# A graph and expert kernel: the residual sum moved from VectorE to POOL, and the LayerNorm scales written without a copy

## The chip, the core and the metric

The kernel runs on one core of a Trainium2 chip. The metric is the device time of one execution in microseconds; the kernel before takes 737.58 us in the median of three runs (737.19 to 738.8). TensorE is called PE in the profile, VectorE DVE, ScalarE ACT, GpSimd POOL, and SyncE, which issues most DMAs, SP.

## The reference

For each of 128 graphs with 128 nodes and 128 features (all fp32), a residual graph layer, and then a residual mixture of two out of eight experts on all 16384 tokens:

```python
# x, adj: [128, 128, 128]
ln = lambda x: (x - mean(x)) / sqrt(var(x) + 1e-5)
d = sum(adj, -1) ** -0.5
norm_adj = adj * d[:, :, None] * d[:, None, :]
x = x + relu(norm_adj @ (ln(x) @ W.T + b))          # graph layer
# expert layer, input t = ln(x)
logits = t @ Wr + br
top_p, top_idx = top_k(softmax(logits), 2)
xn = ln(t)                                          # a LayerNorm of the LayerNorm
y_e = gelu((xn * ln_g[e] + ln_b[e]) @ W1[e] + b1[e]) @ W2[e] + b2[e]
x = x + sum over the two experts of weight * y_e
```

Because the expert layer normalises twice, a token needs two factors from its variance v: `(v + EPS) ** -0.5` for the logits, and, for the experts' input, a factor whose radicand is `v + EPS * (v + EPS)`.

## The kernel before

All engines run their own instruction streams, written by hand, and meet by semaphores only. Nothing is reordered by a planner: the order in the source is the order on the engine, and a waiting instruction holds all that stands behind it on its engine.

**Graph stage** (to about 190 us). The 128 graphs are taken in 32 units of four (`GPU = 4`, `UNITS = 32`). The work on a unit is cut into stages 0 to 5 (`STAT1`, `XD`, `GNN`, `STAT2`, `TURN`, `LOGITS`); in step t an engine does stage s of unit t - s. `steps` writes the steps 0 to 11 out, runs the steps 12 to 29 in a loop of three rounds of six, in which counts of semaphores and sliced addresses are computed in registers, and writes the rest out again. Per step:

- SP loads `x_in` and `adj_in` of a unit (ring of six buffers), and stores x1 of the unit in stage TURN; each waits for `x1_ok`. From step 31 it also issues the four loads of experts' weights, behind the stores.
- VectorE (from L884): stage XD turns y1 into the scales `mr`, `dinv`, `xs`, `nms` (L891 to L898). STAT1 makes mean and variance of x (`bn_stats` L904, `bn_aggr` L911), the degrees (L909) and both radicands z1 (L914, L915). STAT2 adds x1 = x + relu (L921, 128x512 fp32), makes its statistics (L924), copies the former unit's two powers y2 and its mean into the table `scales` (L932, L934), makes mean and variance (L938) and from them both radicands z2, the second from the first (L941, L943, with a wait on `ve_ok` between them). LOGITS multiplies the router's product by the scale (L949).
- POOL (from L475): y1 = z1 ** -0.5 (L480) and y2 = z2 ** -0.5 (L485), each of 128x8. It also fills tables of constants in the steps 3 to 6 (`tables`) and makes the experts' high biases after step 2 (`high_biases`).
- ScalarE (from L579): x's normalised form `xd` (L585), copies out of PSUM (`adjT` L592, `x1T` L605, `aggT` L610) and relu (L598). From step 33 on it also splits the experts' weights (`halves`).
- TensorE (from L692): transposes of x1 (L698) and adj (L705), the router (L712), the GNN's product (L722) and the aggregation (L731); from step 34 on, products for the experts' weights (`products`).

**Routing** (to some 270 us) and the **expert stage** (155 tiles of 128 tokens, L833) follow. SP writes `scales` to the token rows in DRAM once the routing weights are in it (L372), from where the expert stage gathers them. The relation in time of the graph stage's last steps and the weights' preparation is a matter of one order on each engine.

The table `scales` is [128 partitions, 128 graphs, 5]: two powers, mean, two routing weights.

Of the kernel before, what the change touches and what calls it, by code (L numbers as in the profile page):

```python
# [8 lines left out]
ALU = mybir.AluOpType  # L9
# [3 lines left out]
P = 128  # L13
EPS = 1e-5
TINY = 1.2e-38
WSCALE = 64.0
GPU = 4
# [3 lines left out]
RING_A, RING_B = 6, 12  # L21
# [95 lines left out]
def gnn_moe(nc, x, adj, gnn_w, gnn_b, wr, br, ln_g, ln_b, w1, b1, w2, b2, out):  # L117
# [28 lines left out]
    with ExitStack() as ctx:  # L146
# [71 lines left out]
        with ExitStack() as a:  # L218
# [17 lines left out]
            z2 = sb("z2", [P, 2, 2 * GPU], where=a)  # L236
            y2 = sb("y2", [P, 2, 2 * GPU], where=a)
            dinv = sb("dinv", [P, RING_A, GPU], where=a)
# [30 lines left out]
        with ExitStack() as early:  # L269
# [29 lines left out]

        (stats1_ok, mv1_ok, stats2_ok, mv2_ok, ve_ok, z1_ok, y1_ok, z2_ok, y2_ok, adjT_ps, adjT_ok, dinv_ok, xs_ok, xd_ok,  # L300
         agg_ps, agg_ok, gnn_ps, relu_ok, x1_ok, scale_ok, x1T_ps, x1T_ok, lg_ps, lg_ok) = (sem("a_" + n) for n in (
             "stats1", "mv1", "stats2", "mv2", "ve", "z1", "y1", "z2", "y2", "adjT_ps", "adjT", "dinv", "xs", "xd",
             "agg_ps", "agg", "gnn_ps", "relu", "x1", "scale", "x1T_ps", "x1T", "lg_ps", "lg"))
# [34 lines left out]
        def _(sp):  # L338
# [29 lines left out]
            sp.dma_start(rows[TOKENS:TOKENS + 1, :], zero_row[:, :]).then_inc(pad_st, 16)  # L368

            sp.wait_ge(scale_ok, UNITS)  # L370
            sp.wait_ge(wab_ok, 1)
# [9 lines left out]
        def _(pool):  # L381
# [92 lines left out]

            def step(t):  # L475
                if t.active[STAT1]:
                    u, m, r = t.unit(STAT1)
                    ge(pool, z1_ok, u + 1)
                    ge(pool, xs_ok, u - 1)
                    pool.tensor_tensor(y1[:, r % 2], z1[:, r % 2], neg_half[:, 0:2 * GPU], ALU.pow).then_inc(y1_ok, 1)  # L480
                if t.active[STAT2]:
                    u, m, r = t.unit(STAT2)
                    ge(pool, z2_ok, u + 1)
                    ge(pool, scale_ok, u - 1)
                    pool.tensor_tensor(y2[:, r % 2], z2[:, r % 2], neg_half[:, 0:2 * GPU], ALU.pow).then_inc(y2_ok, 1)  # L485
                if isinstance(t.i, int) and t.unit(0)[0] == 2:
                    high_biases()
                if isinstance(t.i, int) and SEEDS <= t.unit(0)[0] < SEEDS + 4:
                    tables(t.unit(0)[0])
# [386 lines left out]
        def _(dve):  # L876
# [7 lines left out]
            def step(t):  # L884
# [31 lines left out]
                if t.active[STAT2]:  # L916
                    u, m, r = t.unit(STAT2)
                    ge(dve, relu_ok, u + 1)
                    ge(dve, rows_st[r], 16 * m)
                    ge(dve, x1T_ps, u - RING_A + 1)  # L920
                    dve.tensor_tensor(x1[:, r], x_in[:, r], relu[:, r % 2], ALU.add).then_inc(x1_ok, 1)  # L921
                    ge(dve, x1_ok, u + 1)
                    for c in range(GPU):
                        last = dve.bn_stats(stats2[:, r % 2, c], x1[:, r, c])  # L924
                    last.then_inc(stats2_ok, 1)
                    ge(dve, stats2_ok, u + 1)
                    ge(dve, scale_ok, u - 1)
                if t.active[TURN]:
                    u, m, r = t.unit(TURN)
                    ge(dve, y2_ok, u + 1)  # L930
                    units = scales[:, bass.ds(GPU * u, GPU), :]
                    dve.tensor_copy(units[:, :, 0:2].rearrange("p c n -> p n c"),  # L932
                                    y2[:, r % 2].rearrange("p (n c) -> p n c", c=GPU))
                    dve.tensor_copy(units[:, :, 2], mv2[:, r % 2, :, 0]).then_inc(scale_ok, 1)  # L934
                if t.active[STAT2]:
                    u, m, r = t.unit(STAT2)
                    for c in range(GPU):
                        last = dve.bn_aggr(mv2[:, r % 2, c], stats2[:, r % 2, c])  # L938
                    last.then_inc(mv2_ok, 1)
                    ge(dve, mv2_ok, u + 1)  # L940
                    dve.tensor_scalar(z2[:, r % 2, 0:GPU], mv2[:, r % 2, :, 1], EPS, None, ALU.add).then_inc(ve_ok, 1)  # L941
                    ge(dve, ve_ok, u + 1)
                    dve.scalar_tensor_tensor(z2[:, r % 2, GPU:], z2[:, r % 2, 0:GPU], EPS, mv2[:, r % 2, :, 1],  # L943
                                             ALU.mult, ALU.add).then_inc(z2_ok, 1)
                if t.active[LOGITS]:
                    u, m, r = t.unit(LOGITS)
                    ge(dve, lg_ps, u + 1)
                    ge(dve, scale_ok, u + 1)
                    dve.tensor_tensor(logits[:, bass.ds(GPU * u, GPU), :],  # L949
                                      bank[6 + r % 2][:, 0:GPU * LW].rearrange("p (c l) -> p c l", l=LW)[:, :, 0:E],  # L950
                                      scales[:, bass.ds(GPU * u, GPU), 0].unsqueeze(2).to_broadcast([P, GPU, E]),
                                      ALU.mult).then_inc(lg_ok, 1)
                if isinstance(t.i, int) and t.unit(0)[0] == 4:
# [254 lines left out]
```

## Time and profile before

| what | value |
|---|---|
| median of three runs | 737.58 us |
| the profiled execution, its own time | 736.74 us |
| its span (first to last instruction) | 735.0 us |
| busy over the span: PE, DVE, ACT, POOL | 644.2, 584.1, 531.0, 458.2 us |
| granted clock of TensorE, mean | 0.952 |

The busy time of a whole span says little here, because three stages with different limits follow each other. A timeline row gives start and length in microseconds from the span's start, the engine, the line of the kernel and the instruction; rows that end in a bracket tell how long the engine was idle before and who released it. An instruction's length includes its latency, so the next one may start before it ends: costs within a chain are therefore taken from start to start.

### The profile page before, as it was taken

The page shows a single profiled execution, that of the slowest core. Times are in us where ns is not written, and L with a number is a line of the kernel's source. Part 1 is how long each engine was busy: PE and PEld are TensorE (multiplying, and loading weights), DVE is VectorE, ACT ScalarE, POOL GpSimd, SP SyncE. Part 2 cuts the span into 40 slices and gives each one's busy share as a digit, 9 for nine tenths or more (in the row PEclk, how much of TensorE's full clock was granted, in tenths as well). Part 3 has the DMA queues.
Part 4 walks back from the last instruction along what each step waited for, and adds up shares of the span by engine and source line. Part 5 has one row for each costly group of instructions (what it writes and reads, how often), then busy time and mean ns, then how long its engine had stood idle before and what let it go on. Part 6 is the DMA issues. An engine that isn't in the chain of part 4 may idle for free.

```text
span 735.0 us, 25011 instructions
## 1 busy us (share of the span) xinstructions
PE 644.2 (88%) x9162; PEld 603.3 (82%) x9162; DVE 584.1 (79%) x1823; ACT 531.0 (72%) x947; POOL 458.2 (62%) x433
## 2 busy tenths in 40 slices
PE   3687777777865859999999999999999999999996
PEld 3676666667521639999999999999999999999996
DVE  4699999899778986777777777777777777777774
ACT  3787777777672937777777777777777777777773
POOL 6977666666302045767767767767767767767753
PEclk9899999999995559999999999999999999999999
DMA  4245545546606901111111111111111111112210
GB/s 149 87 130 147 155 131 149 151 128 176 211 0 9 8 18 36 49 48 46 47 48 46 48 47 45 45 44 49 47 44 48 48 44 48 48 47 47 39 18 2
DMA packets 55297, 50.13 MB, mean 68 GB/s; under 512 B 23824, under 2 KB 40358, under 8 KB 55190
## 3 DMA queue, kind: packets, MB, share of 16 engines
q1 hardware_dynamic: 44626, 29.63, 17.3%
q0 software_dynamic: 9920, 18.90, 10.6%
q8 instruction: 74, 1.21, 0.7%
q14 instruction: 33, 0.27, 0.1%
q10 hardware_dynamic: 644, 0.12, 0.1%
HBM read 31.57 MB, written 18.81 MB: 69 GB/s over the span
## 4 chain that ended last, share of the span: by engine, by line
PE 68%; DVE 3%; ACT 2%; issue 1%; DMA 1%; POOL 0%; POOLq 0%; DVEq 0%
PE banks L833 58%; PE banks L802 3%; PE banks L840 2%; PE banks L756 1%; PE banks L750 1%; PE banks L767 1%; DVE r_slot L1065 1%; DMA tile_row<-token_rows,list_i 1%; PE banks L712 0%; ACT graph_before L636 0%; ACT iota_q L634 0%; ACT hi_step L652 0%; PE banks L751 0%; ACT hid_h L675 0%; DVE onehot L1041 0%
## 5 line engine op out<-in xcount | busy, mean ns | idle before, releaser
L1180 DVE TENSOR_TENSOR hid_l<-banks,hid_h 128x1024 f16<-128x1024 f32 x155 | 189.8, 1225 | 93.9 <-ACT banks L677 93.9
L833 PE MATMUL banks<-xh,wts 128*128 128x128 f16 x2480 | 235.2, 220 | 2.2 <-DVE xl L1146 2.2
L675 ACT ACTIVATE hid_h<-banks 128x1024 f16<-128x1024 f32 x155 | 158.7, 1024 | 104.4 <-PE banks L833 104.4
L833 PE MATMUL banks<-wts,hid_h 128*128 x2480 | 233.0, 219 | 0.0
L833 PE MATMUL banks<-wts,hid_l 128*128 x1240 | 223.7, 219 | 0.0
L530 POOL DMA_INDIRECT out<-result,list_i x155 | 157.4, 1015 | 100.1 <-DVE result L1157 99.8
L833 PE MATMUL banks<-xl,wts 128*128 128x128 f16 x1240 | 217.7, 220 | 0.0
L522 POOL DMA_INDIRECT tile_row<-token_rows,list_i x155 | 160.5, 1036 | 83.9 <-issue 83.9
L833 PEld LDWEIGHTS banks<-xh,wts 128*128 x2480 | 198.5, 98 | 2.7 <-DVE xl L1146 2.7
L833 PEld LDWEIGHTS banks<-wts,hid_h 128*128 128x128 f16 x2480 | 190.6, 98 | 1.8
L677 ACT ACTIVATE banks<-banks 128x1024 f32<-128x1024 f32 x155 | 156.2, 1008 | 4.9
L833 PEld LDWEIGHTS banks<-xl,wts 128*128 x1240 | 122.0, 98 | 0.1
L833 PEld LDWEIGHTS banks<-wts,hid_l 128*128 128x128 f16 x1240 | 121.4, 98 | 0.0
L480 POOL TENSOR_TENSOR y<-z,neg_half 128x8 f32<-128x8 f32 x32 | 63.1, 1971 | 35.5 <-DVE z L915 35.3
L585 ACT ACTIVATE xd<-x_in,nms,xs 128x128 f32<-128x128 f32 x128 | 52.7, 482 | 39.9 <-DVE nms L898 39.9
L833 PE MATMUL banks<-wts,ones 128*128 x310 | 67.9, 219 | 1.2 <-DVE result L1157 1.2
L485 POOL TENSOR_TENSOR y<-z,neg_half 128x8 f32<-128x8 f32 x32 | 53.7, 1679 | 21.8 <-DVE z L943 21.8
L1157 DVE SCALAR_TENSOR_TENSOR result<-banks,tile_row,part 128x128 f32<-128x128 f32 x155 | 54.3, 350 | 5.4
L731 PE MATMUL banks<-adjT,xd 128*128 128x128 f32 x256 | 38.5, 295 | 19.6 <-ACT xd L585 19.6
L1164 DVE TENSOR_SCALAR xn<-tile_row 128x127 f32<-128x127 f32 x155 | 52.5, 339 | 2.1 <-DMA tile_row<-token_rows,list_i 2.0
L1153 DVE SCALAR_TENSOR_TENSOR part<-banks,tile_row 128x128 f32<-128x128 f32 x155 | 53.2, 343 | 1.2 <-PE banks L833 1.2
L731 PEld LDWEIGHTS banks<-adjT,xd 128*128 128x128 f32 x256 | 32.6, 199 | 25.5 <-ACT xd L585 25.5
(199 smaller groups left out, 915.2 us busy)
## 6 DMA issues: line engine op xcount, KB each, us to landing
x_in<-in_x SPq DMA_DIRECT2D x32, 256.0 KB, 3.0
adj_in<-in_adj SPq DMA_DIRECT2D x32, 256.0 KB, 3.4
token_rows<-x SPq DMA_DIRECT2D x32, 256.0 KB, 3.2
tile_row<-token_rows,list_i POOLq DMA_INDIRECT x155, 2.7
out<-result,list_i POOLq DMA_INDIRECT x155, 2.3
w_f<-in_w SPq DMA_DIRECT2D x2, 1024.0 KB, 6.5
token_rows<-scales SPq DMA_DIRECT2D x1, 256.0 KB, 21.6
gnn_w_in<-in_gnn_w ACTq DMA_DIRECT2D x1, 64.0 KB, 3.1
```

What stands on the lines that cost most here:

```text
L480: pool.tensor_tensor(y1[:, r % 2], z1[:, r % 2], neg_half[:, 0:2 * GPU], ALU.pow).then_inc(y1_ok, 1)
L485: pool.tensor_tensor(y2[:, r % 2], z2[:, r % 2], neg_half[:, 0:2 * GPU], ALU.pow).then_inc(y2_ok, 1)
L522: pool.indirect_dma_start(tile_row[:, r, :], None, rows[:, :], bass.IndirectOffsetOnAxis(ap=list_i[:, u:u + 1].bitcast(U32), axis=0), boun ...
L530: pool.indirect_dma_start(out_rows, bass.IndirectOffsetOnAxis(ap=list_i[:, u:u + 1].bitcast(U32), axis=0), result[:, r, :], None, bounds_c ...
L585: last = act.activation(xd[:, r % 2, c], x_in[:, r, c], ACT.Identity, bias=nms[:, r % 2, c:c + 1], scale=xs[:, r % 2, c:c + 1])
L675: act.activation(hid_h[:, u % 3], z, ACT.Gelu, scale=1.0 / WSCALE).then_inc(hh_ok, 1)
L677: act.activation(z, z, ACT.Gelu, scale=1.0 / WSCALE).then_inc(hid_ok, 1)
L731: last = pe.matmul(bank[2][:, c * P:(c + 1) * P], xd[:, r % 2, c], adjT[:, r % 3, c * P:(c + 1) * P], start=True, stop=True)
L833: last = pe.matmul(out, stationary, moving, start=start, stop=stop)
L1153: dve.scalar_tensor_tensor(part[:, u % 2], y_n[0], tile_row[:, r, D + 2:D + 3], tile_row[:, r, 0:D], ALU.mult, ALU.add).then_inc(part_ok, 1)
L1157: dve.scalar_tensor_tensor(result[:, r], y_n[1], tile_row[:, r, D + 3:D + 4], part[:, u % 2], ALU.mult, ALU.add).then_inc(res_ok, 1)
L1180: dve.tensor_tensor(hid_l[:, u % 3], z_u, hid_h[:, u % 3], ALU.subtract).then_inc(hl_ok, 1)
```

## The change

The sum x1 = x_in + relu (with its three waits) goes from VectorE to POOL, as POOL's first work in a step, ahead of both powers. POOL's second power writes its two results per graph straight into `scales`, with a stride of five floats; the tile `y2` and VectorE's copy L932 are gone. VectorE's second radicand is computed as v * (1 + EPS) + EPS * EPS from the variance, no longer from the first radicand, so the semaphore `ve_ok` and its wait go. VectorE's order changes too: the logits' product comes right after the statistics of x1, and the copy of the mean after `bn_aggr`, ahead of z2. The waits follow: `scale_ok` now counts the mean's copy only, `y2_ok` the powers.

```diff
--- before.py
+++ after.py
@@ -234,7 +234,6 @@
             z1 = sb("z1", [P, 2, 2 * GPU], where=a)
             y1 = sb("y1", [P, 2, 2 * GPU], where=a)
             z2 = sb("z2", [P, 2, 2 * GPU], where=a)
-            y2 = sb("y2", [P, 2, 2 * GPU], where=a)
             dinv = sb("dinv", [P, RING_A, GPU], where=a)
             xs = sb("xs", [P, 2, GPU], where=a)
             mr = sb("mr", [P, 2, GPU], where=a)
@@ -297,9 +296,9 @@
         prep_ps, prep_ok = sem("prep_ps"), sem("prep_ok")
 
 
-        (stats1_ok, mv1_ok, stats2_ok, mv2_ok, ve_ok, z1_ok, y1_ok, z2_ok, y2_ok, adjT_ps, adjT_ok, dinv_ok, xs_ok, xd_ok,
+        (stats1_ok, mv1_ok, stats2_ok, mv2_ok, z1_ok, y1_ok, z2_ok, y2_ok, adjT_ps, adjT_ok, dinv_ok, xs_ok, xd_ok,
          agg_ps, agg_ok, gnn_ps, relu_ok, x1_ok, scale_ok, x1T_ps, x1T_ok, lg_ps, lg_ok) = (sem("a_" + n) for n in (
-             "stats1", "mv1", "stats2", "mv2", "ve", "z1", "y1", "z2", "y2", "adjT_ps", "adjT", "dinv", "xs", "xd",
+             "stats1", "mv1", "stats2", "mv2", "z1", "y1", "z2", "y2", "adjT_ps", "adjT", "dinv", "xs", "xd",
              "agg_ps", "agg", "gnn_ps", "relu", "x1", "scale", "x1T_ps", "x1T", "lg_ps", "lg"))
 
         link, pool_link, gap_ok, exp_ok, share_ok, wab_ok, pairs_ok, count_ps, count_ok, total_ps, tiles_ok, tiles_ps = (
@@ -367,6 +366,7 @@
             sp.wait_ge(consts, CONSTS)
             sp.dma_start(rows[TOKENS:TOKENS + 1, :], zero_row[:, :]).then_inc(pad_st, 16)
 
+            sp.wait_ge(y2_ok, UNITS)
             sp.wait_ge(scale_ok, UNITS)
             sp.wait_ge(wab_ok, 1)
             sp.dma_start(rows_c[:, :, D:ROW], scales[:, :, 1:5]).then_inc(wab_st, 16)
@@ -473,6 +473,12 @@
                 pool.wait_ge(b2_ok, 2)
 
             def step(t):
+                if t.active[STAT2]:
+                    u, m, r = t.unit(STAT2)
+                    ge(pool, relu_ok, u + 1)
+                    ge(pool, rows_st[r], 16 * m)
+                    ge(pool, x1T_ps, u - RING_A + 1)
+                    pool.tensor_tensor(x1[:, r], x_in[:, r], relu[:, r % 2], ALU.add).then_inc(x1_ok, 1)
                 if t.active[STAT1]:
                     u, m, r = t.unit(STAT1)
                     ge(pool, z1_ok, u + 1)
@@ -481,8 +487,10 @@
                 if t.active[STAT2]:
                     u, m, r = t.unit(STAT2)
                     ge(pool, z2_ok, u + 1)
-                    ge(pool, scale_ok, u - 1)
-                    pool.tensor_tensor(y2[:, r % 2], z2[:, r % 2], neg_half[:, 0:2 * GPU], ALU.pow).then_inc(y2_ok, 1)
+                    pool.tensor_tensor(scales[:, bass.ds(GPU * u, GPU), 0:2].rearrange("p c n -> p n c"),
+                                       z2[:, r % 2].rearrange("p (n c) -> p n c", c=GPU),
+                                       neg_half[:, 0:2 * GPU].rearrange("p (n c) -> p n c", c=GPU),
+                                       ALU.pow).then_inc(y2_ok, 1)
                 if isinstance(t.i, int) and t.unit(0)[0] == 2:
                     high_biases()
                 if isinstance(t.i, int) and SEEDS <= t.unit(0)[0] < SEEDS + 4:
@@ -915,41 +923,31 @@
                     dve.tensor_scalar(z1[:, r % 2, 0:GPU], mv1[:, r % 2, :, 1], EPS, None, ALU.add).then_inc(z1_ok, 1)
                 if t.active[STAT2]:
                     u, m, r = t.unit(STAT2)
-                    ge(dve, relu_ok, u + 1)
-                    ge(dve, rows_st[r], 16 * m)
-                    ge(dve, x1T_ps, u - RING_A + 1)
-                    dve.tensor_tensor(x1[:, r], x_in[:, r], relu[:, r % 2], ALU.add).then_inc(x1_ok, 1)
                     ge(dve, x1_ok, u + 1)
                     for c in range(GPU):
                         last = dve.bn_stats(stats2[:, r % 2, c], x1[:, r, c])
                     last.then_inc(stats2_ok, 1)
                     ge(dve, stats2_ok, u + 1)
+                    ge(dve, y2_ok, u - 1)
                     ge(dve, scale_ok, u - 1)
-                if t.active[TURN]:
-                    u, m, r = t.unit(TURN)
+                if t.active[LOGITS]:
+                    u, m, r = t.unit(LOGITS)
+                    ge(dve, lg_ps, u + 1)
                     ge(dve, y2_ok, u + 1)
-                    units = scales[:, bass.ds(GPU * u, GPU), :]
-                    dve.tensor_copy(units[:, :, 0:2].rearrange("p c n -> p n c"),
-                                    y2[:, r % 2].rearrange("p (n c) -> p n c", c=GPU))
-                    dve.tensor_copy(units[:, :, 2], mv2[:, r % 2, :, 0]).then_inc(scale_ok, 1)
+                    dve.tensor_tensor(logits[:, bass.ds(GPU * u, GPU), :],
+                                      bank[6 + r % 2][:, 0:GPU * LW].rearrange("p (c l) -> p c l", l=LW)[:, :, 0:E],
+                                      scales[:, bass.ds(GPU * u, GPU), 0].unsqueeze(2).to_broadcast([P, GPU, E]),
+                                      ALU.mult).then_inc(lg_ok, 1)
                 if t.active[STAT2]:
                     u, m, r = t.unit(STAT2)
                     for c in range(GPU):
                         last = dve.bn_aggr(mv2[:, r % 2, c], stats2[:, r % 2, c])
                     last.then_inc(mv2_ok, 1)
                     ge(dve, mv2_ok, u + 1)
-                    dve.tensor_scalar(z2[:, r % 2, 0:GPU], mv2[:, r % 2, :, 1], EPS, None, ALU.add).then_inc(ve_ok, 1)
-                    ge(dve, ve_ok, u + 1)
-                    dve.scalar_tensor_tensor(z2[:, r % 2, GPU:], z2[:, r % 2, 0:GPU], EPS, mv2[:, r % 2, :, 1],
-                                             ALU.mult, ALU.add).then_inc(z2_ok, 1)
-                if t.active[LOGITS]:
-                    u, m, r = t.unit(LOGITS)
-                    ge(dve, lg_ps, u + 1)
-                    ge(dve, scale_ok, u + 1)
-                    dve.tensor_tensor(logits[:, bass.ds(GPU * u, GPU), :],
-                                      bank[6 + r % 2][:, 0:GPU * LW].rearrange("p (c l) -> p c l", l=LW)[:, :, 0:E],
-                                      scales[:, bass.ds(GPU * u, GPU), 0].unsqueeze(2).to_broadcast([P, GPU, E]),
-                                      ALU.mult).then_inc(lg_ok, 1)
+                    dve.tensor_copy(scales[:, bass.ds(GPU * u, GPU), 2], mv2[:, r % 2, :, 0]).then_inc(scale_ok, 1)
+                    dve.tensor_scalar(z2[:, r % 2, 0:GPU], mv2[:, r % 2, :, 1], EPS, None, ALU.add)
+                    dve.tensor_scalar(z2[:, r % 2, GPU:], mv2[:, r % 2, :, 1], 1.0 + EPS, EPS * EPS, ALU.mult,
+                                      ALU.add).then_inc(z2_ok, 1)
                 if isinstance(t.i, int) and t.unit(0)[0] == 4:
                     low_biases()
```

## Rows read from the trace of the kernel before

**Rows 1.** Busy time by engine (instruction counts in brackets), clock, DMA: 100 to 140 us

```profile
100.00:140.00 40.00, 29.59 (x239) 27.07 (x238) 35.84 (x210) 28.87 (x77) 26.85 (x15) 1.00 0.50 146
```

**Rows 2.** Timeline, one written-out step, VectorE (DVE) and POOL: start, length, work

```profile
57.11 0.16 DVE L891 SCALAR_TENSOR_TENSOR mr<-mv,y 128x4 f32<-128x4 f32 x1
57.16 1.64 POOL L485 TENSOR_TENSOR y<-z,neg_half 128x8 f32<-128x8 f32 x1 [0.45 <-DVE z L943]
59.61 0.16 DVE L915 TENSOR_SCALAR z<-mv 128x4 f32<-128x4 f32 x1
59.68 0.68 DVE L921 TENSOR_TENSOR x<-x_in,relu 128x512 f32<-128x512 f32 x1
59.85 2.01 POOL L480 TENSOR_TENSOR y<-z,neg_half 128x8 f32<-128x8 f32 x1 [1.05 <-DVE z L915]
60.40 0.87 DVE L924 BATCH_NORM_STATS2 stats<-x 128x6 f32<-128x128 f32 x4
61.86 0.17 DVE L941 TENSOR_SCALAR z<-mv 128x4 f32<-128x4 f32 x1
62.06 0.16 DVE L943 SCALAR_TENSOR_TENSOR z<-z,mv 128x4 f32<-128x4 f32 x1
62.14 0.19 DVE L949 TENSOR_TENSOR logits<-banks,scales 128x32 f32<-128x32 f32 x1
62.25 0.16 DVE L891 SCALAR_TENSOR_TENSOR mr<-mv,y 128x4 f32<-128x4 f32 x1
```

**Rows 3.** Timeline, one looped step of VectorE

```profile
122.81 0.16 DVE L891 SCALAR_TENSOR_TENSOR mr<-mv,y 128x4 f32<-128x4 f32 x1
126.01 0.87 DVE L924 BATCH_NORM_STATS2 stats<-x 128x6 f32<-128x128 f32 x4
127.65 0.17 DVE L941 TENSOR_SCALAR z<-mv 128x4 f32<-128x4 f32 x1
128.17 0.16 DVE L891 SCALAR_TENSOR_TENSOR mr<-mv,y 128x4 f32<-128x4 f32 x1
```

**Rows 4.** POOL's elementwise work of other sizes: timeline, then the list by form

```profile
225.22 0.46 POOL L506 TENSOR_TENSOR r_t<-r_first,r_w 128x128 f32<-128x128 f32 x1
226.75 2.55 DVE L1059 TENSOR_TENSOR from_before<-graph_before,counts 128x1792 f16<-128x1792 f16 x2
227.17 1.19 POOL L510 TENSOR_TENSOR scales<-r_w,r_t 128x128 f32<-128x128 f32 x1
L466 POOL TENSOR_SCALAR b_hl<-b_in 8x512 f16<-8x512 f32 x1 | 1.5, 1507 | 0.2 <-POOL y L480 0.2
```

**Rows 5.** Timeline, the first power and the instruction that waits for it

```profile
8.42 1.67 POOL L480 TENSOR_TENSOR y<-z,neg_half 128x8 f32<-128x8 f32 x1 [0.60 <-DVE z L915]
10.13 0.16 DVE L891 SCALAR_TENSOR_TENSOR mr<-mv,y 128x4 f32<-128x4 f32 x1 [1.86 <-POOL y L480]
```

**Rows 6.** Busy time in the four stretches of POOL's tables, 31.10 to 49.25 us: their sum

```profile
sum 4.33, PE 3.33 PEld 2.99 DVE 4.14 ACT 4.09 POOL 3.80; mean PE 0.83 PEld 0.75 DVE 1.03 ACT 1.02 POOL 0.95
```

**Rows 7.** Timeline of VectorE, start of steps 4 and 8

```profile
29.65 0.16 DVE L891 SCALAR_TENSOR_TENSOR mr<-mv,y 128x4 f32<-128x4 f32 x1 [5.52 <-POOL y L480]
51.96 0.16 DVE L891 SCALAR_TENSOR_TENSOR mr<-mv,y 128x4 f32<-128x4 f32 x1
```

**Rows 8.** Timeline of the tail: load of w2, its first user, TensorE's product

```profile
184.22 0.84 SPq L363 DMA_DIRECT2D w_f<-in_w  x1
191.28 0.63 ACT L620 ACTIVATE wts<-w_f 128x512 f16<-128x512 f32 x1 [0.88 <-DMA w_f<-in_w]
193.18 1.12 PE L756 MATMUL banks<-w_f,ident_w 128*128 128x512 f32 x2
```

**Rows 9.** Timeline, ScalarE and TensorE in a looped step

```profile
125.38 1.12 ACT L598 ACTIVATE relu<-banks,dinv 128x128 f32<-128x128 f32 x4
126.38 0.60 ACT L605 ACTIVATE x1T<-banks 128x512 f32<-128x512 f32 x1
128.90 1.08 PE L722 MATMUL banks<-gnn_v,aggT 128*128 128x128 f32 x8
```

## The prediction

> **What bounds the kernel now.** I read the profile in this order: the busy slices, the waits, then single steps of the timeline. The execution has a graph stage (0 to some 190 us), a routing stage (to 270) and the expert stage, in which TensorE runs without a break. The change touches the graph stage alone, so everything behind it can only move as a block. In the stage's steady part VectorE is busy 35.84 of 40 us, TensorE 29.59, ScalarE 28.87, POOL 26.85 [rows 1]. VectorE waits for no other engine there: its gaps are its own short waits between dependent small instructions. So the stage runs at VectorE's pace.
>
> The kernel has two forms of this step. Steps 0 to 11 and from 30 on are written out: one lasts 62.25 - 57.11 = 5.14 us between two starts of `mr` [rows 2]. Steps 12 to 29 run in a loop with three rounds, where counts and addresses are computed in registers: 128.17 - 122.81 = 5.36 us [rows 3]. The 0.2 us more lies behind `stats2` and ahead of `logits`, where the sliced addresses are: from the first `bn_stats` of x1 to the first line of z2 is 1.64 us there [rows 3], against 1.46 us written out [rows 2].
>
> **What VectorE loses.** The add of 128x512 fills 60.40 - 59.68 = 0.72 us of the step [rows 2]. The copy of y2 goes (some 0.08 us), and with `ve_ok` the wait between the two lines of z2: 62.06 - 61.86 = 0.20 us becomes the 0.08 of two independent small instructions. 0.72 + 0.08 + 0.12 = 0.92 us, which leaves VectorE some 4.2 us of its own work a step. If VectorE stayed the bound, the stage would gain 29 x 0.9 = 26 us. It doesn't stay the bound.
>
> **What the add costs on POOL (call it P).** The trace has no 128x512 add there. Downward, a 128x128 multiply takes 0.46 us [rows 4]; four of those, start-up counted four times, are 1.83 us. Both are far ends. A one-input instruction of 512 elements with an fp16 result took 1.51 us [rows 4]. With some 0.2 us of fixed cost in the 0.46, 512 elements cost 0.2 + 4 x 0.26 = 1.24 us; with 0.1, 1.54. I take P = 1.30 us, near the first of these, because the fp32 multiply needs no conversion, and keep 1.1 to 1.55 for the range. The Trainium skill (GPSIMD Engine Reference, section 3.1) gives 4497 ns for a 2048-element fp32 add on this engine; as an estimate from that page, with the 0.46 of the row as the second point, the slope is 2.1 ns and P would be 1.27 us, and the sum below 0.9 us better.
>
> **The new loop between the engines.** POOL's order in a step becomes x1 (unit u), y1 (unit u+3), y2 (unit u). y2 needs z2, z2 needs the x1 that POOL has just made, and the next x1 is queued behind y2. So these lie end to end in every step:
> - x1 on POOL: P = 1.30.
> - POOL to VectorE: `mr` starts 10.13 - (8.42 + 1.67) = 0.04 after POOL's power ends [rows 5].
> - first `bn_stats` of x1 to the end of z2: 1.46 between its first instruction and z2's first line [rows 2], less two copies (0.16), plus `logits` (62.25 - 62.14 = 0.11), plus one copy (0.08), then 0.08 to z2's second line and its 0.16: 1.73.
> - VectorE to POOL: 59.85 - (59.61 + 0.16) = 0.08 [rows 2].
> - y2: 1.64 [rows 2].
> Sum 4.79, say 4.80 us, against 5.14. y1 lies in the shadow: it starts when x1 ends and takes 1.64, while z2 comes 1.85 after x1. It takes 1.64 and not the 2.01 seen now: the 2.01 starts with the add still on VectorE (59.68 + 0.68 = 60.36, and 60.36 + 1.50 = 61.86 is its end) [rows 2], and 1.67 stands where no add runs [rows 5]. So removing the add from VectorE also takes 0.37 from POOL. VectorE needs y1 for `mr` about when it has finished z2. Its own 4.2 us hide in the loop.
>
> In the looped form the same chain has 0.18 more ahead of z2 [rows 2, 3], some 0.08 more for `logits`' address, which now stands inside it, and 0.05 to 0.1 for the mean's copy and for y2's address, which POOL has not had to compute so far: 4.80 + 0.35 = 5.15 us, against 5.36.
>
> **Writing the scales' table directly.** y2's eight results go out with a stride of five floats. POOL's 128-element products into that table took 1.19 us against 0.46 for dense ones, but a VectorE product with two inputs ran beside it from 226.75 [rows 4], so the row bounds it: (1.19 - 0.46) / 128 x 8 = 0.05 us at most a step, nothing at least. In place.
>
> **What moves past POOL's tables.** Before step 3 POOL makes the high halves of the biases, and in steps 3 to 6 it fills tables of constants, 3.80 us in all [rows 6]. Now they are hidden: POOL is free for over a microsecond a step. After the change they stand between y2 and the next x1, on the chain. From the `mr` of step 4 at 29.65 to that of step 8 at 51.96 are 22.3 us [rows 7]. After: the first x1 stands ahead of y1 when POOL gets free, +1.3; then four steps of 4.80 and the 3.80 of tables, 23.0. Together 1.3 + 23.0 - 22.3 = +2.0 us.
>
> **The tail.** In step 32 `mr` comes 1.7 us after the x1 of that loop, the next x1 ends 3.1 after that. Before, x1 ends 59.68 + 0.68 - 57.11 = 3.25 after `mr` [rows 2] where STAT1 lies between, and step 32 has no STAT1 (some 2.1 us): 1.15. So x1 and, behind it in SP's order, its store and the load of the first half of w2 go out 1.9 us later against the rest. That load is issued at 184.22 and ScalarE stood 0.88 us for it at 191.28, while TensorE reaches the product that needs it at 193.18 [rows 8]. 191.28 + 0.63 + 1.9 = 193.8: +0.7 us for the tail. The last x1, which PE transposes at 194.4, comes about there too; it is not another term.
>
> **ScalarE and TensorE.** Their own loop is a floor: x1T ends at 126.98, `gnn` ends at 128.90 + 1.08 = 129.98, then relu's 126.38 - 125.38 = 1.00 and x1T's 0.60: 4.6 us [rows 9]. Under 4.80, but only just: nothing under 4.6 is to be had.
>
> **Sum**, against the profiled execution (736.74 us, span 735.0; it lies 0.84 under the median 737.58):
> - loop form, 19 intervals (its rounds' ends cost what they cost): 19 x 0.21 = -4.0
> - start: +2.0, then three intervals up to step 11 at 0.34: +1.0
> - last two intervals before the tail: -0.7
> - tail: +0.7
> -4.0 + 1.0 - 0.7 + 0.7 = -3.0: 733.7 for that execution, **734.6 us** for the median, 0.4% faster.
>
> **Rivals.**
> *POOL's add or its strided power is dearer than I think, and the new loop is slower than the old step.* Every 0.1 us in the chain counts some 28 times: 2.8 us. The point of no change is P = 1.30 + 3.0 / 28 = 1.41 us. With P = 1.55, or 1.40 with 0.15 of register work, +7 - 3.0 = +4: 741.6 us. For it: the 1.51 us row; against it: the dense multiply at 0.46. With the far end of 1.83 it would be 749.
> *The two engines keep each other off memory.* The trace shows it: a power that starts while VectorE's two-input add runs ends 0.37 late [rows 2]. After the change y2 starts while VectorE runs the four small two-input instructions of `mr` to `nms`; today they start with it, 57.16 against 57.11, and y2 still takes 1.64 [rows 2]. If it costs 0.1 a step, 2.8 us: 737.4, no change. The Trainium skill (SBUF - State Buffer, the section on the two separate sides) says that whoever of the two comes first holds the shared ports for its whole instruction. The row agrees for VectorE's add as the holder. By that rule z1, on VectorE beside POOL's add, would be held until the add's end; z1 is wanted only then, so the sum stays.
> *The add is cheap* (P = 1.1): -3.0 - 0.2 x 28 = -8.6, 729 us, at the floor of 4.6.
> *The edit doesn't do what it says* can't well be: the order of each engine is written out by hand in the diff.
>
> **Chances.** Forecast (731.5 to 736): 0.48. Cheap add, 729: 0.08. Even, some 737.4: 0.14. Slower by the first rival, some 741.6: 0.30. A measurement of this kernel tells about 0.2%, 1.5 us, from no change. Faster 0.56, same 0.14, slower 0.30. Range 729 to 742: it leaves out the upper part of the slow case and a gain above the cheap one.
>
> **What would show it.** P in the row of POOL's add; the written-out step at 4.80 and the looped one at 5.15 between two `mr`; POOL's line of y1 back to 1.64; waits of VectorE's `bn_stats` of x1 for POOL, some 0.5 us a step, in the list of waits; POOL busy 4.6 of a step; `mr` of step 8 at 54.0; ScalarE's wait for w2 longer by nearly 2 us. Wrong if the add takes over 1.41 us, if the looped step is over 5.3, or if the chain doesn't pass through POOL.

## Result and profile after

The changed kernel takes **732.73 us** in the median of four runs (732.28 to 733.78), beside 737.92 us of the kernel before on the same chip (four runs, 737.19 to 738.8): a ratio of 0.9931, 95% interval 0.9914 to 0.9948, so 0.5% to 0.9% faster. The forecast was 734.6, in a range of 729 to 742. The profiled execution takes 732.74 us with a span of 730.9 us and a mean granted clock of 0.950; before it was 736.74, 735.0 and 0.952.

The page's list of busy time over the span, then the busy times of 100 to 140 us (columns as in [rows 1]):

```profile
PE 642.7 (88%) x9162; PEld 602.1 (82%) x9162; DVE 570.5 (78%) x1759; ACT 531.0 (73%) x947; POOL 485.6 (66%) x465
```

```profile
100.00:140.00 40.00, 30.84 (x241) 28.69 (x240) 34.94 (x207) 32.31 (x87) 35.25 (x24) 0.96 0.52 154
```

Over the whole span VectorE lost 13.6 us of work (584.1 before) and POOL got 27.4 more (458.2). In the 40 us of the steady part VectorE's 35.84 became 34.94 and POOL's 26.85 became 35.25 [rows 1]. A round of six looped steps takes 31.03 us now, so a step holds 34.94 / 40 x 5.17 = 4.5 us of VectorE (0.3 more than the 4.2 of the prediction) and 35.25 / 40 x 5.17 = 4.6 us of POOL.

**One written-out step after** (timeline; compare [rows 2]):

```profile
55.94 1.27 POOL L481 TENSOR_TENSOR x<-x_in,relu 128x512 f32<-128x512 f32 x1
56.38 0.37 DVE L919 BATCH_NORM_AGGREGATE mv<-stats 128x2 f32<-128x6 f32 x4
56.78 0.45 DVE L922 TENSOR_SCALAR z<-deg 128x4 f32<-128x4 f32 x1
57.38 1.65 POOL L486 TENSOR_TENSOR y<-z,neg_half 128x8 f32<-128x8 f32 x1 [0.17 <-DVE z L923]
59.05 1.65 POOL L490 TENSOR_TENSOR scales<-z,neg_half 128x8 f32<-128x8 f32 x1
59.06 0.21 DVE L899 SCALAR_TENSOR_TENSOR mr<-mv,y 128x4 f32<-128x4 f32 x1
60.65 1.27 POOL L481 TENSOR_TENSOR x<-x_in,relu 128x512 f32<-128x512 f32 x1
```

From one sum on POOL to the next are 60.65 - 55.94 = 4.71 us, against 5.14. POOL's three instructions stand end to end but for 0.17 us: sum 1.27, power 1.65, power 1.65. The first power waits for z1, and z1's first line, an instruction on four elements, lasts 0.45 us: it ends with POOL's sum (at 57.21) and not before. `bn_aggr` runs under the same sum at its usual length.

**One looped step after** (compare [rows 3]):

```profile
121.69 1.26 POOL L481 TENSOR_TENSOR x<-x_in,relu 128x512 f32<-128x512 f32 x1
122.13 0.85 DVE L922 TENSOR_SCALAR z<-deg 128x4 f32<-128x4 f32 x1
124.03 0.19 DVE L937 TENSOR_TENSOR logits<-banks,scales 128x32 f32 x1 [0.17 <-DVE stats L928]
124.67 0.17 DVE L947 COPY scales<-mv 128x4 f32 x1 [0.16 <-DVE mv L944]
124.82 0.17 DVE L949 TENSOR_SCALAR z<-mv 128x4 f32<-128x4 f32 x1
125.17 1.67 POOL L490 TENSOR_TENSOR scales<-z,neg_half 128x8 f32 x1 [0.40 <-DVE z L949]
126.80 1.26 POOL L481 TENSOR_TENSOR x<-x_in,relu 128x512 f32<-128x512 f32 x1
```

The step is 126.80 - 121.69 = 5.11 us, against 5.36. Here the second power waits 0.40 us for z2, which comes through VectorE's chain: held z1 (0.85 us), `bn_stats`, then two short stops of its own, 0.17 and 0.16 us ahead of the two instructions whose addresses are computed (L937, L947).

**Sizes by form**, 40 to 180 us (busy, mean ns of one | idle before):

```profile
L486 POOL TENSOR_TENSOR y<-z,neg_half 128x8 f32<-128x8 f32 x27 | 44.5, 1647 | 5.0 <-DVE z L923 5.0
L481 POOL TENSOR_TENSOR x<-x_in,relu 128x512 f32<-128x512 f32 x28 | 35.4, 1266 | 0.0
L490 POOL TENSOR_TENSOR scales<-z,neg_half 128x8 f32 x18 | 29.8, 1655 | 8.4 <-DVE z L949 8.4
L928 DVE BATCH_NORM_STATS2 stats<-x 128x6 f32<-128x128 f32 x112 | 24.4, 280 | 2.3 <-POOL x L481 2.3
L922 DVE TENSOR_SCALAR z<-deg 128x4 f32<-128x4 f32 x27 | 19.4, 718 | 0.9
```

**Start of `mr`** of the steps 4 and 8 (compare [rows 7]), then the tail (compare [rows 8]):

```profile
31.16 0.16 DVE L899 SCALAR_TENSOR_TENSOR mr<-mv,y 128x4 f32<-128x4 f32 x1
54.36 0.20 DVE L899 SCALAR_TENSOR_TENSOR mr<-mv,y 128x4 f32<-128x4 f32 x1
```

```profile
179.36 0.84 SPq L362 DMA_DIRECT2D w_f<-in_w  x1
186.19 0.63 ACT L628 ACTIVATE wts<-w_f 128x512 f16<-128x512 f32 x1 [2.35 <-DMA w_f<-in_w]
188.67 0.66 PE L706 MATMUL banks<-ident,x 128*128 128x128 f32 x4 [0.46 <-POOL x L481]
```

**The list of rows and the first gather of the expert stage**, before and after; the first row of each is VectorE's last work on the list, the second POOL's gather:

```profile
265.28 0.17 DVE L1137 SCALAR_TENSOR_TENSOR list_i<-list_f,list_t 128x12 int32<-128x12 f32 x1
266.49 1.39 POOL L522 DMA_INDIRECT tile_row<-token_rows,list_i  x1 [36.87 <-issue]
```

```profile
259.59 0.17 DVE L1135 SCALAR_TENSOR_TENSOR list_i<-list_f,list_t 128x12 int32<-128x12 f32 x1
263.12 1.84 POOL L530 DMA_INDIRECT tile_row<-token_rows,list_i  x1 [39.12 <-issue]
```

Put together as a ledger of the two profiled executions, each row a stretch that ends where the next begins:

| stretch | before | after | difference | forecast |
|---|---|---|---|---|
| start of the first `mr` | 10.13 | 10.52 | +0.39 | 0 |
| `mr` of step 1 to that of step 11 | 57.26 | 57.97 | +0.71 | +1.0 |
| step 11 to 30 (19 intervals) | 104.81 | 97.79 | -7.02 | -4.0 |
| step 30 to 32 | 10.25 | 9.61 | -0.64 | -0.7 |
| step 32 to the list | 82.83 | 83.70 | +0.87 | +0.7 |
| list to gather | 1.21 | 3.53 | +2.32 | 0 |
| gather to the span's end | 468.5 | 467.8 | -0.7 | 0 |
| span | 735.0 | 730.9 | -4.1 | -3.0 |

Some of the gather's delay is made up behind it: the first expert product starts at 269.96, 4.06 us earlier than before (274.02), while the gather is only 3.37 earlier. What differs in between is the second gather: it takes 2.17 us before (268.19) and 0.99 us after (265.26).

### The profile page after: what moved, and what is told of

It is laid out like the page before. It is cut to its first block, busy times and chain, and to the rows that moved or that the text cites. A ratio compares the mean times of both kernels' runs of the same rounds, so it can differ in the third digit from the quotient of the medians.

```text
span 730.9 us, 24960 instructions
## 1 busy us (share of the span) xinstructions
PE 642.7 (88%) x9162; PEld 602.1 (82%) x9162; DVE 570.5 (78%) x1759; ACT 531.0 (73%) x947; POOL 485.6 (66%) x465
## 3 DMA queue, kind: packets, MB, share of 16 engines
q8 instruction: 74, 1.21, 0.7%
## 4 chain that ended last, share of the span: by engine, by line
PE 67%; DVE 2%; POOL 2%; ACT 2%; issue 2%; DMA 0%; POOLq 0%; DVEq 0%
PE banks L841 59%; PE banks L810 3%; PE banks L848 2%; PE banks L764 1%; PE banks L775 1%; POOL scales L490 1%; PE banks L758 1%; DVE r_slot L1063 1%; POOL x L481 1%; ACT graph_before L644 0%; ACT iota_q L642 0%; ACT hi_step L660 0%; DMA tile_row<-token_rows,list_i 0%; ACT hid_h L683 0%; DVE onehot L1039 0%
## 5 line engine op out<-in xcount | busy, mean ns | idle before, releaser
L490 POOL TENSOR_TENSOR scales<-z,neg_half 128x8 f32 (+1 forms) x32 | 53.8, 1682 | 14.5 <-DVE z L949 14.0
L486 POOL TENSOR_TENSOR y<-z,neg_half 128x8 f32<-128x8 f32 x32 | 52.7, 1648 | 11.4 <-DVE z L923 11.4
L848 PE MATMUL banks<-ident,xn 128*128 128x128 f32 x155 | 43.7, 282 | 8.4 <-DVE xn L1162 8.4
```

Of the source, the lines that this page charges most:

```text
L490: pool.tensor_tensor(scales[:, bass.ds(GPU * u, GPU), 0:2].rearrange("p c n -> p n c"), z2[:, r % 2].rearrange("p (n c) -> p n c", c=GPU), ...
L848: pe.transpose(bank[4 + u % 2][:, 0:P], xn[:, u % XN], ident[:, :]).then_inc(xT_ps, 1)
```

## Experiments

All times are medians; each ratio is against the kernel before, on the same chip (737.46 us for the first four, 737.87 for the next four, 737.77 for the last two). "Step" is the interval between two `mr` in the profiled execution, written out and looped.

### The sum alone, and all but the sum

`add_only` is the kernel before with this moved, and nothing else:

```diff
 ...
+    if t.active[STAT2]:
 ...
+        pool.tensor_tensor(x1[:, r], x_in[:, r], relu[:, r % 2], ALU.add).then_inc(x1_ok, 1)
     if t.active[STAT1]:
 ...
-    dve.tensor_tensor(x1[:, r], x_in[:, r], relu[:, r % 2], ALU.add).then_inc(x1_ok, 1)
```

> Only the residual sum goes to POOL; y2 keeps its tile and its copy, the second radicand its wait. Chain theory (x1 on POOL, statistics, z2, y2, next x1 end to end): the sum stays on the chain but logits leaves it, so the looped step is 1.26 + 0.04 + 2.00 + 0.08 + 1.65 = 5.03 us and the written-out one 4.85; start and tail losses as with the whole change; total about 732.3. Rival (VectorE's list still sets the pace): 5.36 - 0.72 = 4.64 looped, total about 722. Rival (the gain of the change comes from the copy and the wait that went): no gain here, 737.6 or slower.

`rest_only` is the changed kernel with the same lines moved back to VectorE, ahead of `ge(dve, x1_ok, u + 1)`.

> The sum stays on VectorE; all other parts of the change are in (powers written into the table, second radicand from the variance, VectorE's new order). Chain theory: with the sum on VectorE there is no chain through POOL, VectorE stays the bound with 0.08 + 0.12 us less: 4.94 written out, about 5.16 to 5.2 looped, no loss at the start or in the tail: about 731.5, as good as the whole change. Rival (the gain comes from the moved sum): about 737.

| kernel | time | ratio, 95% interval | step, written out / looped |
|---|---|---|---|
| sum alone | 731.84 | 0.9922 (0.9906 to 0.9937) | 4.82 / 4.98 |
| all but the sum | 732.21 | 0.9926 (0.9910 to 0.9941) | 4.88 / 5.10 |
| both (the change) | 732.73 | 0.9931 (0.9914 to 0.9948) | 4.71 / 5.11 |

```profile
121.09 0.68 DVE L923 TENSOR_TENSOR x<-x_in,relu 128x512 f32<-128x512 f32 x1
121.26 2.01 POOL L480 TENSOR_TENSOR y<-z,neg_half 128x8 f32<-128x8 f32 x1 [0.71 <-DVE z L917]
123.99 1.65 POOL L484 TENSOR_TENSOR scales<-z,neg_half 128x8 f32 x1 [0.72 <-DVE z L947]
```

```profile
121.80 1.27 POOL L481 TENSOR_TENSOR x<-x_in,relu 128x512 f32<-128x512 f32 x1
125.19 1.64 POOL L491 TENSOR_TENSOR y<-z,neg_half 128x8 f32<-128x8 f32 x1 [0.30 <-DVE z L945]
```

Each half alone gives what the whole gives; the gains don't add up. The first gather, which starts 1.2 us behind the list in both halves and 3.5 in the change, doesn't alter that: up to the list they gain 5.30 us (sum alone), 6.24 (all but the sum) and 5.69 (both). Without the sum (first fence) POOL waits 0.72 us for z2, and its first power is back at 2.01 us, which starts while the sum runs on VectorE: VectorE, which has no gap but two stops of 0.17 us, is still the bound, and what it saved are the copy and the wait on `ve_ok`. With the sum alone (second fence) the bound is the loop through both engines, and POOL waits 0.30 us for z2. Both times came within 0.8 us of what was expected. The looped step is then shorter than in the change, 4.98 against 5.11 (a round of six takes 30.65 and 31.07 us), although VectorE has more to do: in the change `logits` and the mean's copy, with their two stops for addresses, stand ahead of z2 on the chain. That is read from the order alone; no run changed it by itself.

### The second power a step later

If the bound is the loop x1, z2, y2, next x1, it opens when y2 is made a step later: then POOL's next x1 waits for no z2 of the same step.

```diff
-                if t.active[STAT2]:
-                    u, m, r = t.unit(STAT2)
+                if t.active[TURN]:
+                    u, m, r = t.unit(TURN)
                     ge(pool, z2_ok, u + 1)
 ...
-            steps(pool, RING_A, UNITS, STAT2, step)
+            steps(pool, RING_A, UNITS, TURN, step)
```

> The changed kernel, with POOL's second power one step later (of the unit before), so that POOL never waits for the z2 that its own sum has just allowed. Chain theory: the looped step falls from 5.11 to POOL's own sum, 1.26 + 0.17 + 1.65 + 1.65 = 4.7 to 4.75, the written-out one stays 4.7: 18 x 0.37 = 6.5 us less than the change, about 726.5. Rival (VectorE or the register work sets the looped step): stays 5.11, 732.7.

Measured 722.85 us, ratio 0.9791 (0.9776 to 0.9806): 9.9 us less than the change, and 3.7 less than expected. Steps: 4.66 and 4.54 to 4.69.

```profile
120.14 1.27 POOL L481 TENSOR_TENSOR x<-x_in,relu 128x512 f32<-128x512 f32 x1
121.59 1.65 POOL L486 TENSOR_TENSOR y<-z,neg_half 128x8 f32<-128x8 f32 x1 [0.18 <-DVE z L923]
123.20 1.66 POOL L490 TENSOR_TENSOR scales<-z,neg_half 128x8 f32 x1
124.83 1.27 POOL L481 TENSOR_TENSOR x<-x_in,relu 128x512 f32<-128x512 f32 x1
```

No wait for z2 is left: from start to start the sum takes 1.45 us (0.18 of it waiting for z1), the powers 1.61 and 1.63, together 4.69. That is POOL's own work with the end of the held z1 in it. So in the looped form the chain through z2 was the bound (0.4 to 0.6 us a step), while in the written-out form taking it away gave only 0.05 us: there POOL's own order of work was as long.

### Half of the sum back on VectorE

```diff
-    pool.tensor_tensor(x1[:, r], x_in[:, r], relu[:, r % 2], ALU.add).then_inc(x1_ok, 1)
+    pool.tensor_tensor(x1[:, r, 0:2], x_in[:, r, 0:2], relu[:, r % 2, 0:2], ALU.add).then_inc(x1_ok, 1)
+    dve.tensor_tensor(x1[:, r, 2:4], x_in[:, r, 2:4], relu[:, r % 2, 2:4], ALU.add).then_inc(x1_ok, 1)
```

> The changed kernel with the sum shared: two graphs of each unit on POOL, two on VectorE. Chain theory: POOL's part costs 0.7 instead of 1.26, looped step 5.11 - 0.56 = 4.55, which is under the floor of ScalarE and TensorE (4.63) and of VectorE (4.2 + 0.36), so 4.65 to 4.8 everywhere: about 726. Rival (the engines hold each other off memory: VectorE's two-input half-sum waits for POOL's to end): the halves lie one behind the other, 0.7 + 0.36, looped step about 4.95, 730.

Measured 730.05 us, ratio 0.9895 (0.9877 to 0.9913); steps 4.61 and 4.97.

```profile
119.64 0.72 POOL L481 TENSOR_TENSOR x<-x_in,relu 128x256 f32<-128x256 f32 x1
120.08 0.31 DVE L922 TENSOR_SCALAR z<-deg 128x4 f32<-128x4 f32 x1
120.37 0.41 DVE L929 TENSOR_TENSOR x<-x_in,relu 128x256 f32<-128x256 f32 x1
123.00 1.65 POOL L490 TENSOR_TENSOR scales<-z,neg_half 128x8 f32 x1 [0.71 <-DVE z L953]
```

The halves don't run at the same time: VectorE's starts at 120.37, when POOL's has just ended (119.64 + 0.72 = 120.36), and step and time are the rival's figures. Its cause isn't shown: VectorE's half stands behind z1 in VectorE's own order, and z1's second line (L923) starts at 120.30, so it could not have begun sooner. The hold is seen on z1's first line only, which takes 0.31 us and not 0.17. POOL waits 0.71 us for z2, while VectorE has no gap but two stops of 0.17 us: with half of the sum back in its list (0.41 us) VectorE bounds the looped step again. Its list fills 4.97 us, and not the 4.2 + 0.36 that were counted; so the rival's number came by luck.

### The hold: POOL's sum beside z2

To see what a held VectorE costs, the late second power was put in another order on POOL: x1, y2, y1, so that the sum starts when VectorE writes z2.

```diff
                 if t.active[STAT2]: ...
-                if t.active[STAT1]: ...
                 if t.active[TURN]: ...
+                if t.active[STAT1]: ...
```

> late_y2 with POOL's order turned to sum, second power, first power. VectorE's four small two-input instructions (mr to nms) now become ready just as POOL begins the next sum. Memory theory (a streaming POOL instruction holds off VectorE's two-input instructions until it ends): mr to nms come 1.26 us late, so the step is about 1.65 + 1.27 + 0.4 + 2.2 + 0.1 = 5.5 us, 26 us slower than late_y2, some 748; a small instruction is seen stretched to over 1 us. Rival (no such hold for reads, only the powers' places change): VectorE's wait for y1 alone, step 4.6 to 4.7, about 723.

Measured 742.0 us, ratio 1.0056 (1.0037 to 1.0075); steps 5.42 to 5.47.

```profile
122.49 1.64 POOL L493 TENSOR_TENSOR y<-z,neg_half 128x8 f32<-128x8 f32 x1 [0.70 <-DVE z L923]
124.09 1.28 POOL L481 TENSOR_TENSOR x<-x_in,relu 128x512 f32<-128x512 f32 x1
124.14 1.25 DVE L949 TENSOR_SCALAR z<-mv 128x4 f32<-128x4 f32 x1
125.31 0.15 DVE L899 SCALAR_TENSOR_TENSOR mr<-mv,y 128x4 f32<-128x4 f32 x1
```

The second line of z2 starts 0.05 us after POOL's sum, lasts 1.25 us instead of 0.16, and ends with it; all of `mr` stands behind. Expected were `mr` to `nms` as the held ones. In the written-out steps it is `mr` that is held (1.22 us from 63.34); in the looped ones the sum catches what stands just ahead of it, this line or, a step before, the mean's copy (1.30 us from 118.49). That y1 now comes last on POOL is not what delays `mr`: y1 ends at 124.13, and `mr` starts at 125.31. 19.2 us lie between the two orders of the same instructions (they ran on different chips, where the kernel before took 737.46 and 737.87 us). The steps came as the theory of the hold expected (5.5), the whole time 6 us below its figure.

### The first gather

```diff
+            for n in range(12):
+                pool.memset(idle_pad[:, n:n + 1], 0.0)
             pool.wait_ge(share_ok, 1)
```

> The changed kernel with 12 one-element memsets on POOL where it is idle for over 30 us, ahead of the routing weights. In the changed kernel, half_add and late_y2 POOL's first gather starts 3.4 us after the token list is ready, in the kernel before, add_only and rest_only 1.1 to 1.2. The two groups hold 197 or 198 POOL instructions ahead of the gather, against 169, 209 and 157. Theory that the position of the gather in POOL's stream does it: with 209 ahead it starts after 1.2 us again, and the expert stage comes 1.0 to 2.2 us earlier: 731. Rival (it hangs on the work in the graph stage, or is chance): 3.4 us again, 732.7.

Measured 731.34 us, ratio 0.9910 (0.9895 to 0.9924).

```profile
259.19 0.17 DVE L1138 SCALAR_TENSOR_TENSOR list_i<-list_f,list_t 128x12 int32<-128x12 f32 x1
260.38 1.40 POOL L533 DMA_INDIRECT tile_row<-token_rows,list_i  x1 [36.76 <-issue]
```

Twelve idle instructions on POOL, and the gather starts 1.2 us after the list and not 3.5. The steps are unchanged (`mr` of step 32 at 175.51). The intervals of this kernel and the change overlap, so the gain in the whole time is not settled; the span is 2.0 us shorter (728.9). In all kernels of this study the delay was one of two: 1.2 us (before, sum alone, all but the sum, this one, both with spread biases) or 3.3 to 3.6 us (the change, late second power, half the sum, and the others). The count of POOL's instructions ahead of the gather, from which this run was expected to gain, does not decide it: the traces have 155 executed ones in the change, which is slow, and 155 with the sum alone and in both kernels with spread biases, which are fast (123 before and with all but the sum, 167 here). What decides between the two is open.

### POOL's tables and the high biases

The prediction put the tables of the steps 3 to 6 on the path with their whole 3.80 us. Here they move to where step 32 and the later ones have no first power to make, in the change itself (tables from step 31) and with the late second power (from step 32):

```diff
-        CONSTS, SEEDS = 14, 3
+        CONSTS, SEEDS = 14, 31
```

> The changed kernel with POOL's tables of constants moved from the steps 3 to 6 to the steps 31 to 34, where POOL has no first power to make from step 32 on. From the start of `mr` of step 4 to that of step 8 the changed kernel takes 23.2 us; four steps of 4.71 are 18.8. Theory of the prediction (the tables' 3.80 us stand on the chain): this stretch falls by 3.1 to 3.8 us, to 19.4 to 20.1, step 32 starts at 172.1 to 172.8 instead of 175.89, and the time is 729.2. Rival (VectorE's low biases of step 4, 1.9 us, would take the same stretch anyway): it falls by 1.2 to 1.9 us only, 731.2. Second rival (as with the second power a step later, where moving the tables gave nothing): no change, 732.7. The first gather can shift each by 2.2 us, so the start of step 32 decides, not the time alone.

> late_y2 with the tables of constants filled in steps 32 to 35, where POOL waits 1.8 to 1.9 us a step for z2, instead of steps 3 to 6. If POOL's 3.8 us of tables lie on the path at the start, as the prediction said: 3.5 to 3.8 us less than late_y2, 719.2. If they are hidden there or come back in the tail: 722.9.

The high biases, four one-input instructions on POOL after step 2 (8.5 us), were then spread, instruction n of them after step n:

```diff
-            def high_biases():
+            def high_biases(n):
 ...
-                if isinstance(t.i, int) and t.unit(0)[0] == 2:
-                    high_biases()
+                if isinstance(t.i, int) and t.unit(0)[0] < 4:
+                    high_biases(t.unit(0)[0])
```

> The same, and POOL's four high biases (8.5 us, all after step 2 in the changed kernel) one each after the steps 0 to 3. Theory: what holds the fourth `mr` (31.16) is POOL alone, as with the second power a step later, where the spread gave 5.2 us there and 4.6 at the end; so 4.6 us less than without it, some 724.6 if the tables count and 728 if they do not. Rival: in the changed kernel the chain through POOL takes back what is spread, since each of its instructions after step 2 counts in full: the biases of the steps 2 and 3 (2 x 2.8 us) stay on the path, and the gain is 3 us at most.

> late_tail_tables with the four instructions of the high biases (1.5, 1.5, 2.8, 2.8 us) spread over steps 0 to 3, where POOL waits 2.7 us a step for z1, instead of one after the other after step 2. Step 4 begins 11.7 us after step 3 now, against 4.4 for the steps before it; spread, about 5.9 us of the 8.8 hide in those waits: 713.5. Rival (VectorE or the loads bound the first steps): less than 2 us gained.

| kernel | time | ratio, 95% interval | `mr` of step 4, 8, 32 |
|---|---|---|---|
| the change | 732.73 | 0.9931 (0.9914 to 0.9948) | 31.16, 54.36, 175.89 |
| tables in the tail | 735.27 | 0.9965 (0.9952 to 0.9979) | 30.88, 52.25, 173.81 |
| and biases spread | 730.75 | 0.9909 (0.9894 to 0.9924) | 25.94, 50.02, 171.63 |
| late second power | 722.85 | 0.9791 (0.9776 to 0.9806) | 30.89, 52.64, 165.72 |
| late, tables in the tail | 722.73 | 0.9797 (0.9781 to 0.9814) | 30.76, 52.68, 165.80 |
| late, and biases spread | **716.95** | 0.9713 (0.9697 to 0.9729) | 25.54, 48.04, 161.13 |

```profile
36.16 1.21 DVE L964 SCALAR_TENSOR_TENSOR wts<-b_in,b_h 1x1024 f16<-1x1024 f32 x1
37.70 1.26 POOL L481 TENSOR_TENSOR x<-x_in,relu 128x512 f32<-128x512 f32 x1
37.75 1.23 DVE L906 SCALAR_TENSOR_TENSOR nms<-mr,dinv 128x4 f32<-128x4 f32 x1
```

The tables cost the start 23.20 - 21.37 = 1.83 us in the change, not 3.80: without them the same steps are held by VectorE's low biases of step 4 (L962 of 0.68 us at 35.55, and L964) and by `nms`, which POOL's sum now catches and holds for 1.23 us. So for this stretch the second of the three expectations is the one that came, and for the time none. With the late second power the tables cost nothing that can be measured.

The time nevertheless rose by 2.5 us. In the tail the loop x1, z2, y2, next x1 is still the chain, and the tables stand in it:

```profile
176.45 1.26 POOL L481 TENSOR_TENSOR x<-x_in,relu 128x512 f32<-128x512 f32 x1
183.00 1.27 POOL L481 TENSOR_TENSOR x<-x_in,relu 128x512 f32<-128x512 f32 x1
188.44 1.26 POOL L481 TENSOR_TENSOR x<-x_in,relu 128x512 f32<-128x512 f32 x1
```

```profile
184.32 1.12 PE L706 MATMUL banks<-ident,x 128*128 128x128 f32 x4 [4.11 <-POOL x L481]
185.23 1.87 PE L720 MATMUL banks<-wr_sb,x1T 128*128 128x104 f32 x8
186.89 1.95 PE L758 MATMUL banks<-w_f,mix 128*128 128x512 f32 x2
```

```profile
178.00:184.00 6.00, 2.21 (x20) 2.01 (x18) 1.99 (x13) 1.65 (x6) 4.18 (x9) 0.87 0.78 231
184.00:190.00 6.00, 5.68 (x17) 3.45 (x18) 3.15 (x15) 1.63 (x3) 3.78 (x8) 0.56 0.70 199
```

These sums stand 6.55 and 5.44 us apart, and 5.77 lie ahead of the first (from 170.68), against 5.10, 4.78 and 4.71 in the change: 3.2 us more, of which 2.1 were won before. TensorE waits 4.11 us for one of them, and then its four transposes take 1.12 us, the router 1.87 and the product 1.95, where the change has 0.63, 1.04 and 1.04 (183.99 to 186.36). The granted clock of this stretch is 0.56 of full speed (it has two levels, 1.2 and 2.4 GHz), after 6 us in which TensorE was busy for 2.21; in the change it is 1.00 throughout. The next transposes, the last of the stage, start 190.49 - 188.67 = 1.8 us later than in the change, and that is what the span has grown by (732.7 against 730.9). Of this the sum ahead of them accounts for 188.44 - 187.35 = 1.1 us; in the rest they stand behind the slower products, the last of which starts at 190.27.

Spread biases brought the fourth `mr` 4.94 us forward in the changed kernel, but by the eighth 2.2 were left, and 2.2 still at step 32, as the rival had it. The time fell by 4.5 us all the same, because the gather started 1.2 us behind the list instead of 3.6. With the late second power 4.7 of 5.2 us stayed at step 32. The time fell by 5.8 us, and here too the gather is part of it: it starts 1.2 us behind the list with the spread biases and 3.3 without. The time expected for that kernel was 713.5, 3.4 us less than it takes.

The kernel with the second power a step later, the tables in the tail and the biases spread beats both: 716.95 us, 20.9 less than before and 15.8 less than the change.

## Why the prediction was right, and which of its steps were wrong

**Right by its own working.**
- P, the sum on POOL: 1.30 us forecast, 1.266 measured. The rivals with P = 1.1 and P = 1.55 fell with it.
- The bound goes from VectorE to the loop through both engines. The looped step was to be 5.15 and is 5.11; the written-out one 4.80 and is 4.71. The late second power shows that the loop is real in the looped form.
- y1 goes from 2.01 back to 1.65 us, and the sum on VectorE is what lengthens it: with all but the sum it is 2.02 again.
- The strided write: 1.655 us on the average in the looped steps against 1.647 of the dense y1 (1.642 of the dense y2 before), so about 0.01 us.
- `mr` of step 8 at 54.36 (54.0 forecast); from step 4 to 8 23.2 us (23.0). But see below.
- The tail: ScalarE's wait for w2 went from 0.88 to 2.35 us, by 1.5 where "nearly 2" was forecast; the load goes out 1.7 us later against `mr` of step 32 ((179.36 - 175.89) - (184.22 - 182.45)), forecast 1.9. From step 32 to the list it is +0.87 (+0.7).
- Rival "the two engines keep each other off": `mr` to `nms` beside the second power took 0.21, 0.15, 0.16, 0.15 us, so hardly anything a step.

**Wrong.**
- *"its rounds' ends cost what they cost"*, the term of 19 intervals at -0.21: it measured -7.0 for -4.0. The steady step gave 0.25 x 19 = 4.8. Of the other 2.3 us, 0.9 lie at the entry of the loop (the two intervals from step 11 to 13 took 11.33 and take 9.90 us) and 1.3 around the ends of the rounds, where two intervals were 5.88 and 5.83 us and now are 5.59 and 4.96: a round of six went from 33.2 to 31.0 us. Before, both intervals around a round's end stood 0.5 us above the steady 5.36; now one stands 0.5 above 5.11 and the other 0.15 below. It is the moved sum that removed the second: with the sum alone the two are 5.54 and 5.04 (steady step 4.98), with all but the sum 5.55 and 5.64 (5.10). By what path, no run here tells.
- *"waits of VectorE's `bn_stats` of x1 for POOL, some 0.5 us a step, in the list of waits"*: the list of waits for 40 to 180 us has a single one, of 2.3 us. The time is there, but z1 has it, a four-element instruction of 0.17 us that lasts 0.72 on the average (up to 1.13). The prediction had z1 held "until the add's end" and set it at nothing, since z1 was wanted only then. It is wanted by POOL: z1 ends with the sum, and the 0.17 us from there to y1 stands in each step.
- *"y1 lies in the shadow"*: in the written-out step POOL is a chain by itself, from start to start 1.44 + 1.67 + 1.60 = 4.71, as long as the one through z2. Opening the latter gave 0.05 us there.
- *"four steps of 4.80 and the 3.80 of tables"*: the sum was right and a part of it not. The tables alone are worth 1.83 us; most of the other 2 us VectorE's low biases hold anyway (35.55 to 37.37 with the tables moved), a piece of work the prediction did not name.
- *"everything behind it can only move as a block"*: the first gather came 2.3 us late against the list, of which 0.7 came back by the end.

The errors add up: -3.0 in the loop, +1.6 from the gather and what came back of it, +0.4 before the first `mr`, -0.1 for the rest make -1.1 (-4.1 in the place of -3.0). The other 0.8 us to the medians is the profiled execution of before, which lay 0.84 under its median, while that of after lies at its own. So the mechanism was right in the main, but that the time came within 1.9 us of the forecast is in part luck: 3.0 us missed in the loop and 1.6 missed at the gather have opposite signs.

The Trainium skill (SBUF - State Buffer, the section on the two separate sides) says that POOL shares one pair of ports with VectorE's instructions that run in a 2-port mode or read two SBUF inputs, and that the first to come has it for its whole instruction. For POOL's sum the trace agrees: z1, z2 and `nms` beside it end with it (0.45 to 1.25 us), while `deg`'s reduction (55.77, 0.69 us) and `bn_aggr` (56.38, 0.37 us), with one input each, run under it at their usual length. Whether the held lines of z, which read one input, run in such a mode, no run here shows; the prediction put z1 under the rule without this condition. For POOL's power it doesn't: `mr` starts 0.01 us after it at 59.06 and lasts 0.21 us, not 1.65.

## What to carry to other kernels

A sum moved to an idle engine makes that engine part of every loop its result closes: write the cycle down (sum, its user, what that user feeds, the next instruction on the same queue) and look whether the queue's last instruction can be made a step later; here that one change of order gave twice what the move gave. Count each engine's own work as a second cycle of its own, with what holds it at the shared ports, and look for a held instruction by its length, since no wait is listed for it. Work "hidden" in the first or last steps must be priced against the work of every engine there: of their 3.8 us the tables cost 1.8 at the start and 3.2 in the tail.

## What the runs showed that was not expected

- A tiny elementwise VectorE instruction (a copy, the lines of z, `mr`, `nms`) that starts beside POOL's 128x512 sum lasts until the sum ends (up to 1.30 us for four elements), while `bn_aggr` keeps its 0.37 us; beside POOL's 1.65 us power it lasts 0.15 to 0.21 us. Two orders of the same instructions differ by 19 us, in the main for this.
- The first gather of the expert stage starts 1.2 or some 3.5 us after its list is ready, and twelve idle instructions ahead of it bring it from one to the other.
- Idle stretches of TensorE in the last steps cost more than themselves: the products after 4.11 us of waiting ran with a granted clock of 0.56.
- A stop of 0.16 to 0.17 us stands ahead of each of VectorE's instructions with a computed address in the changed kernel's looped step (L937, L947); the written-out step has none.
